# Two modulated transformer layers: padded keys, masks, modulation and weight quantising placed on other engines

**Profiler page.** The page is one execution under the profiler, slowest core; times in us unless marked ns, Lnnn a source line. Parts: engine busy times, 40 slices in busy tenths (PEclk is TensorE's granted clock), DMA queues, the critical chain, the costliest instruction groups (busy, mean ns, idle before and its releaser), DMA issues.

```text
span 280.3 us, 3704 instructions; the slowest of 8 cores (254.1 to 280.3 us)
## 1 busy us (share of the span) xinstructions
PE 249.8 (89%) x1286; PEld 154.5 (55%) x1286; DVE 164.1 (59%) x392; ACT 99.3 (35%) x187; POOL 62.2 (22%) x58
## 2 busy tenths in 40 slices
PE   6299999699998989799983999999999999889985
PEld 2153555446765543488763988944346546427363
DVE  2936375734753038385898647493345785624884
ACT  4044306224454650353402223305202754571240
POOL 5704694660000014222295001030000000100000
PEclk9777577955999999999997799999655899995999
DMA  5895071210000006200000000000301000000001
GB/s 148 244 309 105 8 230 45 84 40 0 0 2 0 2 0 179 89 0 1 2 0 0 0 2 0 0 4 0 75 0 39 21 19 0 0 2 0 1 2 37
DMA packets 8626, 11.85 MB, mean 42 GB/s; under 512 B 2816, under 2 KB 5696, under 8 KB 8608
## 3 DMA queue, kind: packets, MB, share of 16 engines
q1 hardware_dynamic: 7856, 10.03, 12.9%
q10 hardware_dynamic: 576, 0.79, 1.0%
q0 software_dynamic: 176, 0.79, 0.8%
HBM read 9.24 MB, written 0.27 MB: 34 GB/s over the span
## 4 chain that ended last, share of the span: by engine, by line
PE 70%; DVE 18%; ACT 5%; issue 3%; DMA 1%; POOL 1%; DVEq 0%; ACTq 0%
PE banks L472 10%; PE banks L746 9%; PE banks L495 9%; PE banks L763 7%; PE banks L513 6%; PE banks L213 6%; PE banks L452 4%; PE banks L529 3%; DVE w_unit L328 2%; PE banks L475 2%; DVE hn L232 2%; PE banks L479 2%; PE banks L499 2%; PE banks L1556 2%; PE banks L1006 1%
## 5 line engine op out<-in xcount | busy, mean ns | idle before, releaser
L631 DVE TENSOR_REDUCE a_negmax<-banks 128x1 f32<-128x512 f32 (+3 forms) x44 | 27.9, 640 | 25.3 <-PE banks L475 24.5
L213 PE MATMUL banks<-zeros_bf 128*128 128x512 bf16 x153 | 41.2, 414 | 1.3 <-POOL zeros_bf L1362 1.3
L495 PE MATMUL banks<-qs,head_keys 128*128 128x512 f32 (+2 forms) x96 | 38.3, 448 | 1.4 <-ACT c_pt L583 1.0
L472 PE MATMUL banks<-head_keys,qs 128*128 128x512 f32 (+3 forms) x80 | 34.2, 462 | 0.0
L583 ACT ACTIVATE a_pt<-banks 128x384 f32<-128x384 f32 (+1 forms) x48 | 24.4, 527 | 26.7 <-PE banks L499 26.4
L763 PE MATMUL banks<-w,moe_hid 128*128 128x128 f32 (+1 forms) x192 | 25.4, 294 | 6.3 <-DVE X L885 6.3
L631 DVE TENSOR_REDUCE c_negmax<-banks 128x1 f32<-128x512 f32 x32 | 21.2, 687 | 15.7 <-PE banks L472 15.6
L763 PEld LDWEIGHTS banks<-w,moe_hid 128*128 128x128 f32 (+1 forms) x192 | 24.9, 208 | 7.8 <-issue 7.2
L495 PEld LDWEIGHTS banks<-qs,head_keys 128*128 128x128 f32 x96 | 20.4, 217 | 13.5 <-ACT c_pt L583 6.7
L213 PEld LDWEIGHTS banks<-zeros_bf 128*128 128x128 bf16 x153 | 15.0, 103 | 20.6 <-issue 6.3
L472 PEld LDWEIGHTS banks<-head_keys,qs 128*128 128x128 f32 x80 | 18.3, 232 | 9.8 <-issue 9.3
(11 more groups left out here) (217 smaller groups left out, 386.0 us busy)
## 6 DMA issues: line engine op xcount, KB each, us to landing
w_raw<-in_W1T SPq DMA_DIRECT2D x2, 704.0 KB, 6.7
w_raw<-in_W2T SPq DMA_DIRECT2D x2, 704.0 KB, 8.9
w<-in_W3T SPq DMA_DIRECT2D x2, 512.0 KB, 10.3
head_keys<-ks SPq DMA_DIRECT2D x16, 64.0 KB, 2.7
head_keys<-ks SPq DMA_DIRECT2D x8, 128.0 KB, 2.3
a_pt<-in_wmod ACTq DMA_DIRECT2D x2, 384.0 KB, 6.6
mods<-modrows_dram POOLq DMA_DIRECT2D x1, 768.0 KB, 5.0
wv_wide<-in_Wv SPq DMA_DIRECT2D x1, 512.0 KB, 4.5
```

What stands on the lines that cost most here:

```text
L213: self.nc.tensor.matmul(bank[:, 0:n], self.zeros[:, 0:P], self.zeros[:, 0:n], start=True, stop=True)
L472: last = nc.tensor.matmul(bank[:, j * keys:(j + 1) * keys], qs[rows, s, q * P:(q + 1) * P], source[rows, 0:keys], start=True, stop=not att ...
L495: last = nc.tensor.matmul(bank[:, c:c + S - first], self.head_keys(h)[:, kb * P:(kb + 1) * P], qs[:, s, first:S], start=True, stop=not att ...
L631: nc.vector.tensor_reduce(self.max[:, s, q, first:first + heads], bank[:, 0:heads * keys].rearrange("p (h k) -> p h k", h=heads), AX.X, AL ...
```

**Starting point.**

| | before |
|---|---|
| time, median of 3 runs | 279.03 us (272.56 to 283.27) |
| profiled execution: its span on the slowest core | 280.3 us |
| spans of the eight cores | 254.1 to 280.3 us |
| mean granted TensorE clock of those two cores | 0.945 and 0.872 |
| busy: TensorE matmul, VectorE, ScalarE, GpSimd | 249.8, 164.1, 99.3, 62.2 us |
| chain that ended last, by engine | TensorE 70%, VectorE 18%, ScalarE 5% |
| mask matmuls L475 and L499 | 64 and 64, mean 255 and 245 ns, 2% of the chain each |
| TensorE busy and clock, 60 to 80 us | 20.0 of 20 us, 0.77 |
| TensorE busy and clock, 80 to 110 us | 27.7 of 30 us, 1.00 |
| TensorE busy and clock, 130 to 187 us | 50.7 of 57 us, 0.94 |

**Computes.**

```python
# x: (8, 512, 128), one sequence per core; c0, c1: (8, 128)
sa, ca, ga, sb, cb, gb = split(silu(c0) @ wmod0)          # six rows of 128 per layer
ga, gb = away_from_zero(ga), away_from_zero(gb)           # sign * max(|g|, 0.25)
h = layernorm(x) * (1 + ca) + sa
x = x + ga * attention0(h)        # 16 heads of 8, causal, ALiBi slopes, softmax, output projection
h = layernorm(x) * (1 + cb) + sb
x = x + gb * moe(h)               # h + 8 experts 128 -> 352 -> 128, top 2 of 8, SiLU gate
sa, ca, ga, sb, cb, gb = split(silu(c1) @ wmod1)          # and again away_from_zero
h = layernorm(x) * (1 + ca) + sa
x = x + ga * attention1(h)        # 8 heads of 16, no mask, values of 128 per head
h = layernorm(x) * (1 + cb) + sb
x = x + gb * ffn_fp4(h)           # 128 -> 352 -> 128, inputs and weights rounded to FP4 by blocks of 16
```

**Change tried.** Five things are changed together:

- ScalarE writes each head's padded keys straight from PSUM (KE), with a column of ones and zeros as scale; the staging tile, the DMA copies and the clearing of head_keys go. The constant key rows of the first attention come from one more small bf16 matmul behind Q and K.
- No mask matmul is left. In S, VectorE adds the mask while it reduces (tensor_tensor_reduce), and 12 spare rows of queries and keys lower blocks of 32 columns within the diagonal block. Behind T, GpSimd zeroes the masked probabilities (affine_select), and PV waits for that.
- The modulation rows are made on all 128 partitions at once (a broadcast column as the stationary operand), VectorE finishes them at the end of the first attention, and the trip through DRAM goes.
- The lead-in of the first attention is reordered: the first transposition comes ahead of MC, the part of wmod that MC needs is loaded by itself, the filler stands ahead of HT (22 banks in place of 13 ahead of MC), W_low and the scaling of W3 on GpSimd come later.
- The weights' FP4 quantising in the MoE is given out in pieces, one behind each hidden chunk from the seventh on.

```diff
 class Attention (tasks):
-                if n == last and s + 2 < self.tiles:
-                    order.append(("K", s + 2))
+                if s and s + 1 < self.tiles:
+                    order += self.keys_made(s + 1, n - last // 2)
+        self.score_rows = [[(3, 0)], [(2, 0)], [(1, 0), (0, 256)]] if causal else [[(q, 0)] for q in reversed(range(TB))]
+        self.score_tiles = [(n, i) for n in range(len(self.score_rows)) for i in range(self.per)]
 class AttentionPhase (tensor):
+            if consts:
+                last = nc.tensor.matmul(bank, sh["consts"][:, side, 0:P], sh["consts"][:, side, P:P + S],
+                                        start=False, stop=True)
...
-                if att.causal:
-                    last = nc.tensor.matmul(bank[:, (j + 1) * keys - P:(j + 1) * keys], identb[:, :],
-                                            sh["mask"][:, 0, :], start=False, stop=True)
+            for q, c in att.score_rows[n]:
+                last = nc.tensor.matmul(bank[:, c:c + att.keys(q)], qs[:, s, q * P:(q + 1) * P],
+                                        self.head_keys(h)[:, 0:att.keys(q)], start=True, stop=True)
...
-                if att.causal:
-                    last = nc.tensor.matmul(bank[:, c:c + P], identb[:, :], sh["mask"][:, 1, :],
-                                            start=False, stop=True)
...
+            if att.causal:
+                pe.wait_ge(sem["masked"], TB * g + kb + 1)
+            else:
+                pe.wait_ge(sem["p_ready"], self.transposed(4 * g + 3, u) + 1)
 (scalar)
+        if kind == "KE":
...
+            if att.causal:
+                last = nc.scalar.activation(out, slot.bank, ACT.Copy, scale=hot)
+            else:
+                last = nc.scalar.activation(out, slot.bank, ACT.Identity, bias=w["k_rows"][:, i:i + 1], scale=hot)
 (vector)
+                if att.causal:
...
+                    last = nc.vector.tensor_tensor_reduce(sums, bank[:, c:c + keys],
+                                                          sh["mask"][:, S - keys:S], 1.0, LOWEST, ALU.add, ALU.max, top)
 (sync gives way to gpsimd)
-                sp.dma_start(self.head_keys(s * att.per + i)[rows, :].bitcast(F32),
-                             sh["ks"][rows, s % 2, :].bitcast(F32))\
-                    .then_inc(self.sem[f"keys{s % 2}_placed"], 16)
+    def gpsimd(self, pool, kind, *k):
+        if kind == "T" and self.att.causal and k[0] % 4 == 3:
+            att, (h, u) = self.att, k
+            g = h // 4
+            pool.wait_ge(self.sem["p_ready"], self.transposed(h, u) + 1)
+            for kb, c in att.units[u]:
+                start = att.starts[u] + c
+                p = self.shared["pt"][:, g % 2, :, start:start + P]
+                self.nc.gpsimd.affine_select(p, p, [[0, 4], [1, P]], ALU.is_ge, 0.0, base=0, channel_multiplier=-1)\
+                    .then_inc(self.sem["masked"], 1)
 class MoePhase, Fp4Weights (vector):
-            if 0 <= e - 2 < 3:
-                fp4.vector(dve, e - 2)
+            for weight, step in fp4.steps(n):
+                fp4.vector(dve, weight, step)
+    FIRST_CHUNK = 6
+    PIECES = ((0, 1, 2), (3,), (5,), (6,), (7,))
+    TURNS = (4, 6, 7)
 adaln_two_layers (order of the first attention):
-        (0, 1): [("Q", 1), ("HIGH", 0), ("LOW", 0)], (0, 2): [("K", 1)],
-        (0, 3): [("MOD", 1), ("HIGH", 1), ("LOW", 1)], (0, 5): [("MOD", 2), ("HIGH", 2), ("LOW", 2)],
...
+        (0, 1): [("MOD", 0)], (0, 2): [("Q", 1)], (0, 3): [("MOD", 1)], (0, 4): [("K", 1)],
+        (0, 6): [("MOD", 2)], (0, 9): [("MOD", 3)], (1, 3): [("V", 0)]}
...
+    a_tasks = L0.tasks(turned + [("MC", 0)] + halves + first(L0), between)
+    at = a_tasks.index(("M", L0.tiles - 1)) + 1
+    a_tasks[at:at] = [("GATES", 0), ("WO", 0)]
 (gpsimd)
-            nc.gpsimd.memset(sh["head_keys"][:, :, :].bitcast(F32), 0.0).then_inc(ready["a_keys_zero"], 1)
...
+            pool.wait_ge(loaded["w3"], 48)
+            for half in range(2):
+                for k in range(3):
+                    w3 = m["w3"][0:CH[k], k, half * EH:(half + 1) * EH, :]
+                    gate = mods[0:CH[k], 1, 2, :].unsqueeze(1).broadcast_to([CH[k], EH, D])
+                    nc.gpsimd.tensor_tensor(w3, w3, gate, ALU.mult).then_inc(ready["w3"], 1)
+                for e in range(EH + 2 * half, EH + 2 * half + 2):
+                    low(pool, e)
 (tensor, modulation)
-                        last = nc.tensor.matmul(slot.bank[0:1, 0:3 * D], csilu[:, n, 0:1],
+                        last = nc.tensor.matmul(slot.bank[:, 0:3 * D], csilu[:, n, 0:1].broadcast_to([P, P]),
                                                 wmod[:, n, 3 * D * half:3 * D * (half + 1)], start=True, stop=True)
```

More of the change, by code:

```diff
@@ L23 @@
 SPARE = 32
+BANDS = 3
+SUMS = 4
+CONSTS = TB * BANDS + 3
+HEAD_KEYS = 12
 HALVES = (range(0, TB // 2), range(TB // 2, TB))
@@ L43, in __init__ @@
         self.rows = 2 + 3 * self.dk + (2 if causal else 0)
-        self.block = 32 if self.rows <= 32 else 64
-        self.per = P // self.block
+        self.block = 28 if causal else 64
+        self.per = 4 if causal else 2
+        assert self.rows <= self.block
+        self.used = self.per * self.block
         self.tiles = heads // self.per
@@ L105, in tasks, with keys_made @@
         return order + self.merge(behind, self.second(self.tiles - 1))
+    def keys_made(self, s, step):
+        return [("K", s)] * (step == 0) + [("KE", s, step)] * (step in range(self.per))
     def merge(self, behind, new):
@@ L273, in modulated_norm @@
     return last
+LOWEST = -3.0e38
 BELOW = 1.0 - 2.0 ** -22
@@ L405, in tensor @@
             if kind == "HT":
-                if k[0] == 0 and not att.causal:
+                if k[0] == 0:
                     sh["clock"].keep(pe, pv, att.keep["HT"])
@@ L424, in tensor @@
             if kind == "S":
-                sh["clock"].keep(pe, pv, att.keep["S"][k[0]])
+                first = att.causal and k == (0, 0, 0)
+                sh["clock"].keep(pe, pv, 4 * BANK if first else att.keep["S"][k[0]])
             if kind == "M":
@@ L450, in tensor @@
             side, rows = int(kind == "K"), slice(32 * k[0], 32 * (k[0] + 1))
+            consts = att.causal
             for part in range(2):
                 last = nc.tensor.matmul(bank, w["places"][rows, side, part, :], sh["parts"][rows, side, part, :],
-                                        start=part == 0, stop=part == 1)
+                                        start=part == 0, stop=part == 1 and not consts)
+            if consts:
+                last = nc.tensor.matmul(bank, sh["consts"][:, side, 0:P], sh["consts"][:, side, P:P + S],
+                                        start=False, stop=True)
         if kind == "V":
@@ L458, in tensor @@
         if kind == "S":
-            s, q, first = k
+            s, n, i = k
             self.slot("Q", s).wait_read(pe)
-            keys, alone = att.keys(q), s == 0 and att.tile_heads[q] == 1
-            if alone:
-                self.slot("K", 0).wait_read(pe)
-            else:
[L467 to L473, removed]
-                if att.causal:
-                    last = nc.tensor.matmul(bank[:, (j + 1) * keys - P:(j + 1) * keys], identb[:, :],
-                                            sh["mask"][:, 0, :], start=False, stop=True)
+            h = s * att.per + i
+            if i == att.per - 1:
+                self.slot("K", s).wait_read(pe)
+            else:
+                pe.wait_ge(sem["keys_ready"], s * (att.per - 1) + i + 1)
+            for q, c in att.score_rows[n]:
+                last = nc.tensor.matmul(bank[:, c:c + att.keys(q)], qs[:, s, q * P:(q + 1) * P],
+                                        self.head_keys(h)[:, 0:att.keys(q)], start=True, stop=True)
         if kind == "M":
@@ L494, in tensor @@
                 first = att.first_query(kb)
-                last = nc.tensor.matmul(bank[:, c:c + S - first],
-                                        self.head_keys(h)[:, kb * P:(kb + 1) * P], qs[:, s, first:S],
-                                        start=True, stop=not att.causal)
-                if att.causal:
-                    last = nc.tensor.matmul(bank[:, c:c + P], identb[:, :], sh["mask"][:, 1, :],
-                                            start=False, stop=True)
+                last = nc.tensor.matmul(bank[:, c:c + S - first], self.head_keys(h)[:, kb * P:(kb + 1) * P],
+                                        qs[:, s, first:S], start=True, stop=True)
             last.then_inc(sem["t_ready"], 1)
@@ L560, in scalar @@
                 .then_inc(sem["high_ready"], 1)
-        if kind == "Q":
+        if kind == "Q" and k[0]:
             slot = self.slot(kind, *k)
@@ L566, in scalar @@
                 .then_inc(slot.read, 1)
[L567 to L573, removed]
+        if kind == "KE":
+            s, i = k
+            slot, h = self.slot("K", s), s * att.per + i
+            if h >= HEAD_KEYS:
```

(75 more changed lines are left out.)

226 lines of the change are left out of this document (100 added, 126 removed).

**After the run.** Run time went down by 11.9%.

The kernel takes 245.77 us (median of 6 runs, 240.65 to 247.63) against 280.61 us of the kernel before (median of 6 runs, 272.56 to 283.5). The ratio, 0.881 with a 95% interval of 0.873 to 0.889, compares fast executions alone, those in which neither die of the chip stood behind the other at a lower clock; the medians are over all executions. The forecast was 258 us, 248 to 269: the direction was right, and the gain was larger than forecast by 12 us.

The account below looks back on a forecast made before the run. TensorE was taken to bound the first attention, with VectorE ending the chain in the lead-in's normalisation and the MoE's quantising. 11 + 3 + 1.5 + 7 - 2, some 21 us off 279, gave 258 us, range 248 to 269.

Parts of the forecast that it names:

- masks: First attention: 128 mask matmuls leave TensorE, priced by their 4% of the chain, not 31 us busy; 11 us off.
- lead-in: Ahead of first attention: normalisations fall from 5.78 to 1.5 us without GpSimd's clearing, longer filler gives part back; 3 us gained.
- copies of keys: First attention's first tiles: the DMA copies of keys fall out of the path; 1 to 2 us, 1.5 in the sum.
- weight quantising: MoE: two weights' one-piece quantising, 13.2 us on the chain, spread behind chunks to fit under TensorE's matmuls; 7 us counted.
- what the change adds: GpSimd's selects ahead of PV, only the last group's exposed, and the gates on VectorE: 2 us against the gain.
- second attention: Second attention: nothing counted as gain or loss.
- The rival of the forecast: First attention: fused reduction at twice 686 ns makes VectorE bound it at over 85 us; about 281 us; no separate chance.

Follow-up runs that it names:

- one edit here: Kernel before, with the broadcast column (128x128 in place of 128x1) as stationary operand of the four MOD products: 273.36 us against 280.57.
- three runs of the old kernel: Kernel before unchanged, with the broadcast column as MOD's stationary operand, and with fillers ahead of 28-row scores; W3 scaling unmoved: 280.61, 273.36, 279.55 us.

**Why the prediction was wrong in size.**

The forecast took a sum of some 21 us off 279: masks 11, lead-in 3, copies of keys 1.5, weight quantising 7, less 2 for what the change adds, and nothing for the second attention. The measured time fell by 35 us. In the mean of the eight cores the four stretches of the kernel became shorter by 4.5 us (lead-in), 13.5 (first attention), 6.5 (MoE) and 5.1 (second attention and FFN). Of the 14 us that the forecast missed, some 5 are the second attention, and some 5 more are the spread of the cores: the slowest, which sets the time, stood 10 us above the mean core before and 5 us after.

**The main cause of the measured gain is TensorE's granted clock.** In the mean of the eight cores the kernel before loses 25.0 us to a clock below full speed and the kernel after 6.4; that is 18.6 of the 29.6 us by which the mean core became shorter. On the cores of one execution such a loss is paid in time nearly one for one: the old kernel's first attention took 80.9 us where 5.1 us were lost and 95.1 us where 17.1 were. The failed step is the one that priced the second attention at nothing, and with it every term in time at the clock of the profile, as if the clock would stay as it was. What brings the clock back was isolated for two places, the full rows in either attention; for the others it is read from the traces.

**The second attention: 0 forecast, 5.1 us measured in the mean core.** Hardly any of TensorE's work goes there. But the scores of its first tile read 50 of 128 rows before, and all 128 rows, with zeros in the rest, after. With those eight matmuls put back to 50 rows, and nothing else, the kernel took 253.6 us in place of 245.8, the stretch behind the MoE grew by 7.1 us in the mean core, and core 0 stood at a clock of 0.50 to 0.58 from 162 to 190 us, with TensorE busy nearly all the time. That is more than the 5.1 us gained, so the other changes cost some 2 us there, or fewer cores happened to fall in the old kernel's profiled execution. With the masks it is the largest effect that the runs isolated, and it comes from the keys that ScalarE pads on their way out of PSUM, which the forecast had taken for 1 to 2 us of saved copies. The clock in the rows stands at 0.50 or 1.00, which are the levels 1.2 and 2.4 GHz, or between them where a stretch holds some of both. The Trainium skill (TensorE: Matmul & The Clock Gate, Part 1: The HAM clock gate) says that the gate has these two states and that activity of the array releases it from the lower one. The levels agree; what the profile counts as busy was not enough in this run, where the clock fell among matmuls on 50 rows and stayed up through the same matmuls with 128.

**Masks: 11 forecast, 6 to 8 measured.** With 128 mask-like matmuls put back on TensorE the kernel took 252.05 us, 6.3 more, and the mean core 8.1 more. Reading the chain's pieces of 0.07 us (128 of them make 9 us) rather than the 31 us of busy time was right; at half clock, where part of the old masks stood, a piece took 0.13 us and more. VectorE did have the room: the fused sum and maximum on 512 columns takes 688 ns where the plain reduction took 686, with 83 ns behind it for reading the result. The rival of the forecast, a reduction at twice the price, did not come true. Of the 2 us counted against the change, TensorE's idle time ahead of PV for GpSimd's selects is 1.0 us on the slowest core.

**Lead-in: 3 forecast, 4.5 measured** (first score at 16.6 in place of 21.1 us in the mean core). The normalisation fell from 5.78 to 1.11 us, as GpSimd no longer clears the keys beside it. The longer filler gives little back: the transposition starts at 8.88 us, 0.6 us behind the end of the normalisation, and the clock up to the first score is 1.00 on all cores, where it had been 0.76 to 0.84. This was read from the traces and not run by itself; nor were the 1.5 us of the copies.

**MoE: 7 forecast, 6.5 measured, but for another reason in part, so the near hit is luck in part.** With the quantising in one piece again the mean core's MoE grows by 2.3 us only. The rest stood before in VectorE's waits for GpSimd: on five of the eight cores an operation on 24 elements took 5.0 us beside GpSimd's clears, and their MoE took 6.6 us more than that of the other three, where it took 1.5 us. With the quantising in one piece in the new kernel, where GpSimd's work lies elsewhere, it takes 0.19 us. The Trainium skill (SBUF — State Buffer, SBUF: two separate sides) says that VectorE and GpSimd share a pair of ports under an exclusive lock; the trace agrees, with 5.01 against 0.19 us.

**The same collision in the first attention was overlooked.** The forecast saw GpSimd's clearing stretch the normalisation, and not that GpSimd's scaling of W3 stretches a 16-element operation of the maxima from 0.19 to 2.27 us, on which TensorE waits 2.79 us, and that the clock is at 0.50 thereafter from 56 to 68 us. This strikes four of the eight cores, whose first attention takes 9.0 us longer than that of the others, and the slowest core is one of them. With that scaling alone moved behind the last maxima no core was struck, the old kernel took 274.4 us in place of 280.6, and its first attention 4.0 us less in the mean core; its MoE then took 2.7 us more, where the other collision struck seven cores in place of five. So the first attention's 13.5 us, close to the 12.5 forecast for masks and copies, are made up of other parts than the forecast has: masks, full rows and this collision.

**What stays open.** Undone one at a time in the new kernel, the masks, the full rows (in each attention) and the spreading make 8.1, 7.3, 2.7 and 3.1 us of the mean core, 21.2 of 29.6 if they add up. The lead-in (4.5 us) and the two collisions (4.5 and 4.1 us in the mean, by comparing struck cores with the others) would make it more than 29.6, so the parts overlap, and how they share the gain is not known. The half clock of all eight cores from 24 to 34 us before is not fully explained: wide stationary operands for the modulation left the clock of 22 to 36 us at 0.63, fillers ahead of the 28-row scores lifted it on four cores, and scores on 54 rows in the mean in the new kernel brought back 2.2 us.

**What to carry to other kernels.**

Ahead of a forecast, read for each stretch what the clock lost there, on the slowest and on the fastest core: where the cores of one program differ by 10% at a like busy time, the clock is a term of the sum, and a change that fills a lead-in or the array's rows can be worth more than the work it removes. Look for VectorE operations on a few elements that take microseconds, core by core, and read what GpSimd does in that moment: where TensorE waited for one here, the wait was paid a second time at half clock. Judge an experiment by the mean core over all executions as well as by the time: one edit here moved the median by 7 us and the mean core not at all. For matmuls that bound a stage, take the piece of the chain, not the mean duration.

**What the runs showed of the hardware that was not expected.**

- Matmuls with the same columns on 50 in place of 128 rows: clock 0.50 from 166 to 170 us in place of 1.00, at 4.00 of 4.00 us busy on both; here a padding with zeros kept the clock.
- A VectorE operation on 24 elements was held for 5.01 us beside several GpSimd operations in a row, from 141.5 to 146.5 us, and not only by the one that ran when it came; on the core where it came at another moment of the same row it took 1.48 us.
- Which cores fall to half clock can hang on such a hold: in three runs of the old kernel a 16-element operation was held for 2.27 us on 7 of 24 cores, and these alone had a clock below 1.00 between 50 and 72 us. After its wait of 2.79 us one of them stood at half clock for some 12 us although busy throughout. One execution of the program gave spans from 254.1 to 280.3 us.
